# Mask scans moved to unevenly spaced slots, VectorE's order within a slot changed, first loads reordered

**Trace summary.** How to read it: one execution, slowest core, us unless ns; L and a number is a source line. 1 busy time by engine, 2 the same in 40 slices (tenths; PEclk the granted TensorE clock), 3 DMA queues, 4 the chain that set the end, 5 groups by cost and what they waited for, 6 DMA issues and landing times.

```text
span 1541.3 us, 21378 instructions
## 1 busy us (share of the span) xinstructions
PE 1210.4 (79%) x7586; PEld 505.4 (33%) x7586; DVE 881.2 (57%) x2330; ACT 902.3 (59%) x1011; POOL 446.3 (29%) x531
## 2 busy tenths in 40 slices
PE   5486789788987888778896888779897788868652
PEld 2233233324342343324332243324333243313122
DVE  2546455566565656557566665556565666455444
ACT  2553566675656756576656756666556757454730
POOL 3535113312252223503243222602243122101203
PEclk9688799999998999899998999989998999988976
DMA  3103465564756554574746645674646547777620
GB/s 119 42 1 69 121 157 150 131 181 112 163 130 170 146 127 113 137 205 103 171 110 156 169 107 145 136 182 126 148 120 130 171 104 188 176 194 159 201 87 16
DMA packets 104686, 206.86 MB, mean 134 GB/s; under 512 B 10368, under 2 KB 66048, under 8 KB 104576
## 3 DMA queue, kind: packets, MB, share of 16 engines
q1 hardware_dynamic: 103424, 201.24, 52.6%
q0 software_dynamic: 1152, 4.19, 0.9%
HBM read 184.43 MB, written 20.97 MB: 133 GB/s over the span
## 4 chain that ended last, share of the span: by engine, by line
PE 50%; DMA 15%; DVE 15%; ACT 10%; issue 7%; POOL 3%; SPq 1%; ACTq 0%; DVEq 0%; POOLq 0%
PE psM L1420 14%; DMA mask_t<-mask_dram 12%; PE psO L1568 10%; PE psM L1485 7%; PE psM L1431 6%; PE psS L1551 5%; PE psO L1533 4%; PE psS L1518 4%; ACT ex L733 3%; ACT ex L725 3%; DMA scratch<-stag 2%; DVE mask_t L888 2%; ACT L701 2%; DVE st L895 1%; DVE stag L1004 1%
## 5 line engine op out<-in xcount | busy, mean ns | idle before, releaser
L733 ACT ACTIVATE ex<-psS 128x1024 f32<-128x1024 f32 x512 | 507.4, 1024 | 332.3 <-PE psS L1551 331.2
L1568 PE MATMUL psO<-ex,vals 128*17 128x512 f32 x2048 | 292.8, 646 | 20.7 <-DVE oT L1016 16.5
L610 POOL TENSOR_SCALAR_AFFINE_SELECT ex<-ex 128x256 f32<-128x256 f32 (+1 forms) x224 | 108.7, 500 | 592.1 <-ACT ex L725 591.6
L888 DVE SCALAR_TENSOR_TENSOR mask_t<-mask_t 128x512 f32<-128x512 f32 x256 | 185.4, 726 | 161.0 <-DMA mask_t<-mask_dram 160.7
L1551 PE MATMUL psS<-q_st,k_st 64*128 64x512 f16 x1024 | 200.4, 405 | 65.3 <-ACT ex L733 62.2
L725 ACT ACTIVATE ex<-psS 128x1024 f32<-128x1024 f32 x160 | 162.8, 1022 | 6.8 <-PE psS L1518 6.6
L1551 PEld LDWEIGHTS psS<-q_st,k_st 64*128 64x128 f16 x1024 | 46.1, 94 | 333.7 <-ACT ex L733 169.3
L1431 PE MATMUL psM<-ident,stag 128*128 128x128 f16 x1024 | 82.9, 236 | 88.7 <-DVE stag L989 45.7
L1004 DVE CAST stag<-psM 128x512 f16<-128x512 f32 x64 | 44.2, 690 | 136.4 <-PE psM L1485 136.3
L804 ACT ACTIVATE k_st<-psM 128x1024 f16<-128x1024 f16 x64 | 65.7, 1026 | 94.8 <-PE psM L1431 94.1
L1518 PE MATMUL psS<-q_st,k_st 128*128 128x384 f16 (+3 forms) x512 | 100.8, 312 | 24.3 <-ACT ex L725 16.1
(11 more groups left out here) (135 smaller groups left out, 1753.6 us busy)
## 6 DMA issues: line engine op xcount, KB each, us to landing
mask_t<-mask_dram SPq DMA_DIRECT2D x256, 512.0 KB, 4.9
scratch<-stag SPq DMA_DIRECT2D x64, 256.0 KB, 2.2
k_st<-scratch SPq DMA_DIRECT2D x128, 128.0 KB, 6.0
q_st<-scratch SPq DMA_DIRECT2D x128, 128.0 KB, 4.3
xT<-xT_dram SPq DMA_DIRECT2D x8, 512.0 KB, 7.6
x_tok<-x_dram SPq DMA_DIRECT2D x8, 512.0 KB, 8.8
ctxT<-ctxT_dram SPq DMA_DIRECT2D x8, 512.0 KB, 5.7
out_dram<-y POOLq DMA_DIRECT2D x8, 512.0 KB, 7.5
```

What stands on the lines that cost most here:

```text
L610: nc.gpsimd.affine_select(out=view, in_=view, compare_op=ALU.is_ge, fill=0.0, base=0, pattern=[[0, view.shape[1]], [1, P]], channel_multip ...
L733: nc.scalar.activation(ex2(g), pair(b, 2, g)[:, :], ACT.Exp, scale=DH ** -0.5).then_inc(sem["exps2"], 1)
L888: v.scalar_tensor_tensor(low, low, 0.0, high, ALU.not_equal, ALU.logical_or, accum_out=mask_bad[:, n:n + 1]).then_inc(sem["mask_seen"], 1)
L1568: ins = mm(psO[0][32 * stream:32 * stream + VW, :], vals2[:, kb, 2 * q + hh, :], ex2(2 * i + hh)[:, j * BANK:(j + 1) * BANK], start=(kb == ...
```

**Old kernel.**

| what | value |
|---|---|
| time, median of 3 runs | 1538.34 us (1528.35 to 1545.24) |
| the profiled execution, its span | 1542.9 us, 1541.3 us |
| busy share: TensorE, ScalarE, VectorE, GpSimd | 79%, 59%, 57%, 29% |
| granted TensorE clock, mean | 0.914 |
| DMA: moved, mean rate | 206.86 MB, 134 GB/s |
| chain that ended last: PE, DMA, DVE, ACT | 50%, 15%, 15%, 10% |

**Task.**

```python
# self attention, causal; amp and phi are projections of x
q_cos, q_sin = q_amp * cos(q_phi), q_amp * sin(q_phi)     # amp: softplus, then RMS per head; phi: pi * tanh
scores = (q_cos @ k_cos.T + q_sin @ k_sin.T) / sqrt(16) * exp(score_log_scale)
x = layernorm(x + (softmax(causal(scores)) @ v) @ Wo.T)

# differential cross attention on ctx, with attn_mask (8, 16, 512, 512) f32
s1, s2 = q1 @ k1.T * SCALE + attn_mask, q2 @ k2.T * SCALE + attn_mask
out = (softmax(s1) - lam * softmax(s2)) @ v
x = layernorm(x + (rms_norm(out) * rms_scale * 0.2) @ W_o)

# router: the 384 best of 512 tokens go through a block, the others stay
x = layernorm(x.at[top_idx].set(gelu(x[top_idx] @ w_block)))
```

**Modification.** Three things are changed. The 32 scans of a batch stand in listed slots, 24 of them in slots 0 to 39 and 8 in slots 40 to 63, where there were 20 and 12; SyncE's loads follow the same list. Within a slot VectorE first does the jobs that read PSUM, then `split_self`, then the scan, then the rest; `cross_reciprocals` comes after the scan, and the statistics of the second layer norm one slot later. The first loads are issued in the order of their use, with three semaphores in place of one, and the jobs that need the late ones are moved into or to the end of the first turn; so is the reordering of two weights on GpSimd.

```diff
+SCANS = (0, 2, 4, 5, 7, 8, 10, 12, 13, 16, 17, 19, 21, 23, 25, 26, 28, 29, 31, 33, 35, 36, 38, 39, 43, 45, 48, 52, 54, 57, 60, 62)
...
+            load(head_scale[:], t["log_scale"].partition_broadcast(P), amp_in)
+            load(w_amp[:, :, 0:D], chunks("WqaT"), amp_in)
             load_xT(Batch(0))
+            load(w_amp[:, :, D:], chunks("WkaT"), amp_in)
+            load(w_phi[:, :, 0:D], chunks("WqpT"), phi_in)
+            load(w_phi[:, :, D:], chunks("WkpT"), phi_in)
+            load(w_v1[:], chunks("WvT"), phi_in)
+            load(lam_in[:], t["lam4"].partition_broadcast(P), late_in)
...
-                    if n % 2 == 0:
-                        m = n // 2 + 2
+                    if n in SCANS:
+                        m = SCANS.index(n) + 2
                         if m < 2 * H and X is not None:
                             load_mask(X, m)
...
                         for a in range(TB):
                             rotate(P_, a)
+                        if P_.n == 0:
+                            order_weights()
...
-                    if X is not None and n % 2 == 0:
-                        scan_mask(X, n // 2)
...
                     if T is not None and n == LAST_BACK:
                         cross_output(T, QUADS2 - 1)
-                        cross_reciprocals(T)
...
-                    if A is not None and n in SPLIT1_LATE:
-                        split_self(A, 1, SPLIT1_LATE[n])
...
-                    if P_ is not None and n in SPLIT1_EARLY:
-                        split_self(P_, 0, SPLIT1_EARLY[n])
...
                     if P_ is not None and n in V1:
                         self_attention_values(P_, V1.index(n))
 
+                    if A is not None and n in SPLIT1_LATE:
+                        split_self(A, 1, SPLIT1_LATE[n])
+                    if P_ is not None and n in SPLIT1_EARLY:
+                        split_self(P_, 0, SPLIT1_EARLY[n])
+                    if X is not None and n in SCANS:
+                        scan_mask(X, SCANS.index(n))
+                    if T is not None and n == LAST_BACK:
+                        cross_reciprocals(T)
...
-                    if T is not None and n == WO2_AT[1]:
+                    if T is not None and n == WO2_AT[1] + 1:
                         layer_norm_stats(T, y, [("y2", a // 2) for a in range(TB)], 2)
...
-            pe.wait_ge(const_in, 16 * N_CONST)
+            pe.wait_ge(amp_in, 16 * N_AMP)
             pe.wait_ge(pool_const, POOL_CONST)
-            pe.wait_ge(dve_const, DVE_CONST)
+            pe.wait_ge(dve_const, DVE_FIRST)
```

More of the change, by code:

```diff
@@ L67 @@
 SPLIT1_EARLY, T1_EARLY = each(47, 3), each(49, 3)
+SCANS = (0, 2, 4, 5, 7, 8, 10, 12, 13, 16, 17, 19, 21, 23, 25, 26, 28, 29, 31, 33, 35, 36, 38, 39, 43, 45, 48, 52, 54, 57, 60, 62)
+assert len(SCANS) == 2 * H
 LAST_BACK, MEAN_AT, RMS_AT, ATT2_AT, WO2_AT = 3, 7, 8, 10, (12, 13)
@@ L282, in build @@
         w_in, w_ready = ctx.enter_context(nc.semaphore("w_in")), ctx.enter_context(nc.semaphore("w_ready"))
-        const_in, const_ok = (ctx.enter_context(nc.semaphore(n)) for n in ("const_in", "const_ok"))
+        amp_in, phi_in, late_in = (ctx.enter_context(nc.semaphore(n)) for n in ("amp_in", "phi_in", "late_in"))
         passed = ctx.enter_context(nc.semaphore("passed"))
@@ L430, in build @@
         block = ctx.enter_context(nc.Block())
-        N_CONST, POOL_CONST, DVE_CONST = 14, 7, 12
+        N_AMP, N_PHI, N_LATE = 3, 3, 8
+        POOL_CONST, DVE_FIRST, DVE_LAMBDA, DVE_LAST = 7, 6, 9, 11
         @block.sync
@@ L438, in chunks, with load @@
                 return t[name].rearrange("(c p) n -> p c n", p=P)
[L440 to L458, removed]
+            def load(dst, src, landed):
+                sp_.dma_start(dst, src).then_inc(landed, 16)
             def load_xT(b):
@@ L507, in stack2 @@
                                       scratch[r, part].rearrange("(h d) s -> d h s", h=HALF)).then_inc(st_in[r], 16)
+            load(head_scale[:], t["log_scale"].partition_broadcast(P), amp_in)
+            load(w_amp[:, :, 0:D], chunks("WqaT"), amp_in)
             load_xT(Batch(0))
+            load(w_amp[:, :, D:], chunks("WkaT"), amp_in)
[3 more added lines that the diff above has]
+            load(lam_in[:], t["lam4"].partition_broadcast(P), late_in)
+            load(w_o1[:], chunks("WoT"), late_in)
+            for i, name in enumerate(("xW_q", "xW_k")):
+                sp_.dma_start(w_new[i], chunks(name)).then_inc(w_in, 16)
+            load(w_v2[:], chunks("xW_v"), late_in)
+            load(w_o2[:], chunks("xW_o"), late_in)
+            load(w_ffn[:], chunks("w_block"), late_in)
+            load(w_route[:], t["w_router"].partition_broadcast(P), late_in)
+            load(rms_col[:], t["rms_tiled"], late_in)
+            load(half_mask[:], t["half_rows"], late_in)
             for turn in MAIN:
@@ L568, in _, with order_weights @@
             pool.wait_ge(pool_const, POOL_CONST)
[L570 to L577, removed]
+            def order_weights():
+                pool.wait_ge(w_in, 2 * 16)
+                for i, w in enumerate((w_q2, w_k2)):
+                    for c in range(DC):
+                        for half in range(2):
+                            cols = slice(half * D, (half + 1) * D)
+                            nc.gpsimd.tensor_copy(w[:, c, cols].rearrange("p (j h d) -> p j h d", j=2, h=HALF),
+                                                  w_new[i][:, c, cols].rearrange("p (h j d) -> p j h d", j=2, h=HALF)
+                                                  ).then_inc(w_ready, 1)
             def square_amplitudes(b, a):
@@ L703, in table, with lambda_exps @@
                     act_func_set_id=TABLES[functions]))
-            act.wait_ge(const_in, 16 * N_CONST)
+            table("exp_ln")
+            act.wait_ge(amp_in, 16 * N_AMP)
+            nc.scalar.activation(head_scale[:], head_scale[:], ACT.Exp).then_inc(act_const, 1)
             act.wait_ge(pool_const, POOL_CONST)
[L707 to L710, removed]
+            def lambda_exps():
+                act.wait_ge(dve_const, DVE_LAMBDA)
+                nc.scalar.activation(lam_sum[:], lam_sum[:], ACT.Exp).then_inc(act_const, 1)
             def rsqrt(b, out, in_, scale, eps, ready, ln_event, event):
@@ L835, in body @@
                         phases(P_)
+                        if P_.n == 0:
+                            lambda_exps()
             def again(b):
@@ L858, in _ @@
             v = nc.vector
[L859 to L866, removed]
             v.memset(bad[:], 0.0).then_inc(dve_const, 1)
@@ L873, in _, with lambda_sums, lambda_weights @@
                 v.memset(bank_o[:, :], 0.0).then_inc(dve_const, 1)
-            dve.wait_ge(act_const, 2)
+            dve.wait_ge(act_const, 1)
             v.tensor_scalar(head_scale[:], head_scale[:], DH ** -0.5, None, ALU.mult).then_inc(dve_const, 1)
[L876 to L879, removed]
             dve.wait_ge(pool_const, POOL_CONST)
+            dve.wait_ge(dve_const, DVE_FIRST + 1)
+            def lambda_sums():
+                dve.wait_ge(late_in, 16 * N_LATE)
+                v.tensor_tensor(lam_prod[:], lam_in[:, 0:4:2, :], lam_in[:, 1:4:2, :], ALU.mult).then_inc(dve_const, 1)
+                dve.wait_ge(dve_const, DVE_LAMBDA - 1)
+                v.tensor_reduce(lam_sum[:], lam_prod[:].rearrange("p a (h d) -> p a h d", d=DH), AX.X, ALU.add
+                                ).then_inc(dve_const, 1)
+            def lambda_weights():
+                v.tensor_scalar(w_o2[:], w_o2[:], rms_col[:], 1.0 - LAMBDA_INIT, ALU.mult, ALU.mult
+                                ).then_inc(dve_const, 1)
+                dve.wait_ge(act_const, 2)
+                v.tensor_tensor(lam_sum[:, 0, :], lam_sum[:, 1, :], lam_sum[:, 0, :], ALU.subtract).then_inc(dve_const, 1)
+                dve.wait_ge(dve_const, DVE_LAST)
+                v.tensor_scalar(lam_w[:, :, 1], lam_sum[:, 0, :], LAMBDA_INIT, None, ALU.subtract).then_inc(dve_const, 1)
+                dve.wait_ge(dve_const, DVE_LAST + 1)
             def scan_mask(b, n):
@@ L1166, in body @@
                 for n in range(SLOTS):
+                    if turn is MAIN[0] and n == TRIG_AT + 1:
+                        lambda_sums()
+                    if turn is MAIN[0] and n == SLOTS - 1:
+                        lambda_weights()
                     if T is not None and n == LAST_BACK - 1:
@@ L1451, in phases @@
             def phases(b, a):
+                if b.n == 0 and a == 0:
+                    pe.wait_ge(phi_in, 16 * N_PHI)
                 project_block(b, ("phi", a), xT, a, w_phi, 2 * D)
@@ L1580, in score_row @@
                                                       for a in range(2 * p, 2 * p + 2)], ident[:])
-            pe.wait_ge(const_in, 16 * N_CONST)
+            pe.wait_ge(amp_in, 16 * N_AMP)
             pe.wait_ge(pool_const, POOL_CONST)
-            pe.wait_ge(dve_const, DVE_CONST)
+            pe.wait_ge(dve_const, DVE_FIRST)
             def body(turn):
```

(2 more changed lines are left out.)

**After the run.** Run time went down by 3.6%.

The changed kernel takes 1478.99 us (median of 4 runs, 1476.5 to 1482.22) against 1533.34 us of the kernel before in the same comparison (1524.77 to 1545.24). The ratio is 0.9642, 95% interval 0.9566 to 0.9717, so it is faster by 3.6%. The profiled executions span 1541.3 and 1480.6 us; that of the kernel before is one of its longer ones, so the spans differ by more than the medians do (60.7 against 54.4 us).

A forecast was written before the change was run, and what follows sets the result against it. It took TensorE to bound a turn's dense middle, mask loads its end and the whole last turn. 1538 - 63 (seven turns) - 10 (start) + 3 (last turn) = 1468 us, between 1430 and 1508.

The forecast's parts named there:

- the seven turns: Turns before the last: without most mask waits at its end, each gets some 9 us shorter, 63 us in all.
- Start: Kernel's start: with three weight loads and xT alone, TensorE starts near 8 us instead of 17.93 us, 10 us earlier.
- Nearly all: VectorE's mask waits outside the last turn: 115 us, about 16 us in each of seven turns, nearly all to go.
- loads spread over the turn: Moving 4 of 12 scans into the slow dense slots spreads mask loads over the turn, at a mean 134 GB/s.
- The same step: Turn's end: the mask sets the pace, DMA at 220 GB/s, share 0.91, the chain through four mask loads, 24.7 us.
- the 9 us: Shortening forecast for each of seven turns; the earlier emptying of PSUM banks was counted within it.
- The last turn: Final turn: bound by loads throughout; uneven slots crowd 24 loads into its first 40 slots, 3 us lost.
- The strongest way to slower: Dense slots: four moved loads each stall VectorE 4.5 us; 18 us lost against 9 won in seven turns, about 1590 us.

**Why the prediction was right, and where it was not.**

The outcome was forecast well: 1468 us against 1478.99 us measured, a gain of 70 us forecast against about 54. What is missing is the seven turns, 50.6 us in the traces where 63 us were forecast. The main cause is that mask loads came late at the end of each turn, and moving 4 of 12 scans out of the last 24 slots took that away. With the listed slots put into the kernel that has only the new order of the first loads (the new start), the time fell from 1525.23 to 1473.82 us, 51.4 us, and slots 52 to 60 of a turn from 17.2 to 11.5 us. With the scans left in every second slot and all mask loads but two removed, the same slots fell to 11.4 us and a full turn from 177.0 to 170.4 us. So lateness cost 6.6 us a turn, and the list takes 8.0 us from one. The chain shows the same: over the first seven cross turns it meets 19 mask loads that land in slots 40 to 63 with the new start alone and one with the listed slots. A piece is loaded two scans ahead, which was four slots: 12.8 us at the 3.2 us a slot of slots 16 to 40, but 5.0 us at the 1.26 us a slot that slots 52 to 64 take without loads (15.1 us for 12). A load took 4.9 us to land in the median, and up to 11.7 us.

- Start, forecast 10 us from loads in the order of use: right. TensorE's first matmul moved from 17.93 to 7.20 us, the first cross turn began 10.7 us earlier, and the new start alone gave a ratio of 0.9936 (0.9911 to 0.9961), 10 us of 1535.
- Seven turns, forecast 9 us each: right in mechanism, too large. The traces give 50.6 us for seven turns, 7.2 us each; a full turn went from 177.4 to 169.5 us, but the first and the seventh gained 4.6 and 6.6 us. The listed slots without the new order took 56.5 us off the seven turns (1196.5 to 1140.0 us), 8.1 us each, so part of what is missing came with the order.
- "Nearly all" of VectorE's mask waits should go: wrong. They fell from 160.7 to 90.1 us; outside the last turn from 123.5 to 66.3 us. The step was mis-sized because it took "loads spread over the turn" for loads in time. A piece is loaded only two scans ahead, behind whatever SyncE has to wait for, and even the listed slots leave one such load in a turn's chain (9.85 us from issue to landing at 598.83 us). Enough of the harmful waits went to give most of the gain: in slots 52 to 60 VectorE waited 6.0 us a turn for mask pieces before and 1.4 us after (mean of the second to the sixth turn). That waits elsewhere could stay at so little cost was not foreseen.
- The same step laid the limit to the rate of the DMA, 220 GB/s at a share of 0.91 at a turn's end. That was half of it. With half of the bytes a load took 4.1 us to land instead of 4.9 us, and the time fell from 1525.23 to 1490.06 us; with the same half in four buffers, issued four scans ahead, the waits went from 95.0 to 2.8 us and the time to 1462.90 us. In the traces each of the two steps takes 26.2 us off the seven turns (1196.5, 1170.3 and 1144.1 us). More lead for whole pieces was not tried. The Trainium skill, "SBUF — State Buffer", section "The DMA setup-cost knee", says that each transfer pays about 2 us that do not scale with its size, and gives a fit; by it 512 and 256 KB would take 3.2 and 2.6 us, an estimate. The trace agrees in kind: the medians are 0.8 us apart, against 0.6 us. They lie 1.7 and 1.5 us above the fit, and the shortest landings, 3.4 and 2.9 us, 0.2 and 0.3 us above it; what made the others longer is not shown.
- VectorE's new order was counted as part of the 9 us: it is no part of it. With the scans in every second slot the order alone is worth 20.9 us (1525.23 to 1504.37 us). In slots 12 to 16 of a turn it saves 2.9 us (15.2 to 12.3 us), and that is not lateness, as with all mask loads but two removed these slots still take 15.4 us: VectorE now empties a bank there ahead of layer-norm statistics and a scan, and TensorE's wait for that bank falls from 24.9 to 11.2 us over the span. In slots 52 to 60 it saves 2.4 us, probably because banks are emptied before VectorE waits for a late piece, and in slots 16 to 40 it loses 2.7 us. On top of the list it brings nothing that these runs show, and may cost a little: the whole change took 1478.99 us (1476.5 to 1482.22) and the listed slots without the order 1473.82 us (1471.78 to 1474.71), though the intervals of the two ratios overlap. A full turn then gains 1.5 us in slots 12 to 16 and loses 2.1 us in slots 16 to 60. Of the 9.0 us by which the seven turns differ in the two traces, 4.3 us stand in the seventh cross turn (145.2 against 140.9 us), where with the new order one mask load of 7.19 us stands in the chain that the other kernel does not have there. Why that load comes later there was not tried.
- The last turn, forecast 3 us worse since its loads are crowded into the first 40 slots: right in sign; its slots take 113.2 us before and 114.4 us after, and 115.0 us with the listed slots alone against 110.3 us with the new start alone. That it is bound by loads throughout was wrong: with all mask loads but two removed its slots still take 99.5 us.
- The strongest way to slower, that four more scans in the dense slots stall VectorE by 4.5 us each, did not happen: slots 16 to 40 take 77.2 us before and 77.5 us after, and 76.5 us with the listed slots alone.

That load, in the chain of the kernel after in its seventh cross turn (start us, us, what):

```profile
1290.89 0.62 DVE mask_t L901 x2
1291.51 0.02 issue
1291.53 7.19 DMA mask_t<-mask_dram
1298.71 0.02 issue
1298.74 0.70 DVE mask_t L901 x2
```

**What to carry to other kernels.**

Place periodic loads by the time that the slots take, not by their count: a fixed step of two slots gave a piece 12.8 us to land in one part of a turn and 5.0 us in another, and it cost most in the second. When an engine waits for a load, look at how far ahead it was issued as well as at the DMA's rate: with half of the bytes in two buffers 95.0 us of waits were left, and with the same half in four buffers, cut from the same SBUF, 2.8 us. Let an engine first do what others wait for: this saved 2.9 us a turn where no load was late, though the same reordering lost 2.7 us elsewhere. But two cures for the same wait do not add up: in slots 52 to 60 the order alone took off 2.4 us, the list alone 5.7 us and both 5.4 us, and over the kernel they took 20.9, 51.4 and 46.2 us off 1525.23 us.

**What was not expected.**

Removing the mask's traffic altogether is worth nothing beyond loading half of it early enough: 1462.60 and 1462.90 us, although the half is 67 MB (206.86 MB moved with all of the mask, 139.75 MB with half of it). This half, issued early enough, cost the kernel nothing that these runs show; whether all of the mask would is not shown.
